# Layer 2 routing: ranks from masked products, a zero fill in 6 KB rows, weights two experts ahead

## The chip, the cores and the metric

The kernel runs on one core of a Trainium2 chip. The metric is the device time of one execution in microseconds. Names of engines in the rows: PE is TensorE's matrix multiply, PEld its weight load, DVE VectorE, ACT ScalarE, POOL GpSimd, SP the engine that here only issues transfers.

## The reference

The program is four layers one after the other on an activation of 8 x 512 tokens by 256 values. Each adds to x a feed-forward layer fed by a recurrent one. Only layer 2's feed-forward part is changed: a mixture of 7 experts, each token sent to its 2 best, each expert with room for 732 of the tokens, taken in order.

```
h = layernorm(x, ln_g, ln_b)
top_vals, top_idx = top_k(h @ Wr, 2); gates = softmax(top_vals)
idx = top_idx.T.reshape(-1)                    # 1st choices of all tokens, then 2nd
onehot = one_hot(idx, 7)
pos = sum(cumsum(onehot, axis=0) * onehot, axis=-1) - 1
keep = pos < CAPACITY                          # computed as 732 rows per expert
xe = zeros((7, CAPACITY, 256)).at[idx, pos].set(h[tok], mode='drop')
ye = (silu(xe @ W1) * (xe @ W3)) @ W2          # per expert; 256 -> 1024 -> 256
out = sum over choices of gate * keep * ye[idx, pos]  + shared expert
```

## The kernel before

Every stage runs between barriers of all engines; inside one, engines are ordered by semaphores only. `l2_ffn` is three blocks, one after the other, in which tokens stand in 32 tiles (`NT`) of 128, that is 8 groups (`GROUPS`) of 4 tiles.

**Routing.** GpSimd clears a tile `zeros`, SP writes it over the whole of `expert_in` (7 x 732 rows of 256 floats, 1 KB each; L1703), and GpSimd waits for that (`zeroed`) before it scatters. Meanwhile VectorE finds the two best experts of each token (L1757, L1760), makes 0/1 `masks`, and TensorE transposes these group by group (L1735), so that a scan along 8192 elements (L1784) can count tokens in order. Counts are transposed back (L1742) and picked out by the masks. From rank and first row of the expert VectorE writes `goes` (L1808), the row a token is sent to, and `comes` (L1810), the row from which it is later fetched. Then it copies indices and rows of a group into `goes_s` and `send`, and GpSimd scatters 128 rows at a time (L1721, 64 times), with two buffers.

**Experts.** For each of 7 experts SP loads 732 rows as a tile of 122 partitions x 6 rows (L1852), w1 and w3 (L1854, L1855), 1 MB each, and w2 (L1858). There is one buffer of each, so those of expert e+1 are asked for once expert e has used them (`ab_pre` for rows, w1 and w3, `y_pre` for w2). TensorE transposes the rows (L1877), VectorE copies them to `rowsT` (L1929), then come 16 steps of `a` and `b` products (L1890) with a sigmoid and two multiplications behind them, and the product with w2 (L1900). ScalarE writes the result to `expert_out`, again as 122 partitions (L1919).

**Combining.** Rows are gathered back by `comes`, weighted by `gate` and added to x. This block is not changed.

The order in each engine is the order of the code. A hardware queue takes SP's transfers in the order of issue. The function is printed here:

Of the kernel before, what the change touches and what calls it, by code (L numbers as in the profile page):

```python
# [14 lines left out]
P = 128  # L15
# [1633 lines left out]
def l2_ffn(nc, sem, xT, ident, hN, scores, out, a):  # L1649
# [14 lines left out]
    with ExitStack() as ctx:  # L1664
# [4 lines left out]
        goes, comes = sb("goes", [P, NT, 2], U32), sb("comes", [P, NT, 2], U32)  # L1669


        with ExitStack() as inner:
# [3 lines left out]
            def ps(n, s):  # L1676
                return inner.enter_context(nc.psum_tensor(f"l2r_ps_{n}", s, F32))

            iota_e, first = sb("iota_e", [P, E8]), sb("first", [P, E8])
            top, idx, idx_f = sb("top", [P, NT, 8]), sb("idx", [P, NT, 8], U32), sb("idx_f", [P, NT, 2])  # L1680
            masks = sb("masks", [P, NT, 2, E8])
            d1, e1, s1 = sb("d1", [P, NT]), sb("e1", [P, NT]), sb("s1", [P, NT])
            one_T = sb("one_T", [E8, 2, B, T])
            count = sb("count", [E8, 2, B, T])
            count_s = sb("count_s", [E8, 2, GROUP])
            pos, base, keep, tmp = (sb(n, [P, NT, 2]) for n in ("pos", "base", "keep", "tmp"))
            prod = sb("prod", [P, TILES, 2, E8])
            goes_s = sb("goes_s", [P, 2, 2 * TILES], U32)
            send = sb("send", [P, 2, TILES, D])
            zeros = sb("zeros", [RP, D])  # L1690
            r_ps, o_ps = ps("r", [P, GROUP]), [ps(f"o{j}", [E8, GROUP]) for j in range(2)]
            names = ("consts", "zeroed", "zero_ready", "exp_in", "expd", "dve_c", "dve_d", "masked", "one_pre",
                     "one_ready", "counted", "cnt_staged", "cnt_pre", "cnt_used", "placed", "passed")
            (consts, zeroed, zero_ready, exp_in, expd, dve_c, dve_d, masked, one_pre, one_ready, counted, cnt_staged,
             cnt_pre, cnt_used, placed, passed) = (sem(f"l2r_{n}") for n in names)

            send_ready, sent = ([sem(f"l2r_{n}{p}") for p in range(2)] for n in ("send_ready", "sent"))
            block = inner.enter_context(nc.Block())

            @block.sync  # L1700
            def _(sp):
                sp.wait_ge(zero_ready, 1)
                sp.dma_start(xe.rearrange("(j p) d -> p j d", p=RP),  # L1703
                             zeros[:].unsqueeze(1).broadcast_to([RP, E * RT, D])).then_inc(zeroed, 16)
                sp.wait_ge(zeroed, 16)

            @block.gpsimd
            def _(pool):
                nc.gpsimd.memset(zeros[:], 0.0).then_inc(zero_ready, 1)
                nc.gpsimd.iota(iota_e[:], pattern=[[1, E8]], base=0, channel_multiplier=0,  # L1710
# [15 lines left out]
                for p in range(2):  # L1726
                    pool.wait_ge(sent[p], GROUPS // 2 * (2 * TILES * 16))
# [733 lines left out]
```

## Time and profile before

| | us |
|---|---|
| median of 3 runs | 5717.36 (5716.53 to 5729.44) |
| the profiled execution's own time | 5721.61 |
| its span, first to last instruction | 5719.9 |
| routing block of layer 2 | 3117.5 to 3317.7 |
| its expert block | 3317.7 to about 3832.8 |
| TensorE busy, whole span | 4727.6 (83%) |
| VectorE, ScalarE, GpSimd busy | 2503.7, 1576.7, 609.6 |

Busy shares are means over stages with different limits. A change to one block is worth what it takes off the chain of waits in that block, since a barrier stands at each end. TensorE's granted clock is given as a share of 2.4 GHz; 0.50 is 1.2 GHz.

### The profile page before, as it was taken

The numbers are of one execution on the slowest core, as the hardware profiler recorded it, in microseconds if no ns is written. First come the engines' busy times: TensorE is split into PE (matmuls) and PEld (weight loads), VectorE is DVE, ScalarE is ACT, GpSimd is POOL, SyncE is SP. The second block draws the span as 40 slices with busy tenths as digits, with TensorE's granted clock in tenths as the row PEclk, the third lists the DMA queues.
The fourth block names the chain that finished last, engine by engine and source line by source line (L and its number), as shares of the span: only waits on it lengthen the run. The fifth ranks groups of instructions, "written<-read, shape, count | busy, mean of one in ns | idle before, by whom it ended". The sixth has DMA issues, their size and how long they took to land. (4 is left out here: it accounts for less than half of the span.)

```text
span 5719.9 us, 207392 instructions
## 1 busy us (share of the span) xinstructions
PE 4727.6 (83%) x84926; PEld 3971.0 (69%) x84934; DVE 2503.7 (44%) x13908; ACT 1576.7 (28%) x9151; POOL 609.6 (11%) x593
## 2 busy tenths in 40 slices
PE   6775568999999998699998269965999999998566
PEld 5774147888888887588886246644888888887233
DVE  1114854455555553244444222225555555555211
ACT  2221222333333332122221011101444444443111
POOL 0000000111111112100010310013000000000144
PEclk6555665899999999699999579985555555555788
DMA  0000010344334445300000122222000000000243
GB/s 35 3 2 17 0 47 3 119 139 137 126 132 147 138 139 180 128 2 2 2 2 10 52 69 65 65 59 86 4 4 4 4 4 4 4 4 4 72 88 75
DMA packets 140979, 311.43 MB, mean 54 GB/s; under 512 B 17508, under 2 KB 109956, under 8 KB 124506
## 3 DMA queue, kind: packets, MB, share of 16 engines
q0 software_dynamic: 41856, 188.63, 10.6%
q1 hardware_dynamic: 93128, 104.96, 5.9%
q8 instruction: 681, 11.16, 0.8%
q10 hardware_dynamic: 5138, 5.25, 0.3%
q14 instruction: 176, 1.44, 0.1%
HBM read 238.61 MB, written 63.71 MB: 53 GB/s over the span
## 5 line engine op out<-in xcount | busy, mean ns | idle before, releaser
L319 PE MATMUL l_ifg<-l_hi,l_wp 128*128 128x8 f16 x12288 | 559.5, 169 | 38.8 <-issue 32.5
L319 PE MATMUL l_ifg<-l_lo,l_wp 128*128 128x8 f16 x12288 | 566.8, 169 | 3.3 <-DVE l_lo L413 3.3
L319 PEld LDWEIGHTS l_ifg<-l_hi,l_wp 128*128 128x128 f16 x12288 | 450.8, 105 | 142.2 <-DVE l_hi L408 104.0
L319 PEld LDWEIGHTS l_ifg<-l_lo,l_wp 128*128 128x128 f16 x12288 | 460.7, 105 | 4.7 <-DVE l_lo L413 4.7
L362 ACT ACTIVATE l_s_if<-l_ifg 128x16 f32<-128x16 f32 x1024 | 189.4, 185 | 698.2 <-PE l_ifg L319 636.1
L1017 PE MATMUL l_ps_h<-l_rowsT,l_wbuf 128*128 128x128 f32 x1920 | 343.3, 298 | 23.3 <-issue 15.6
L397 DVE TENSOR_TENSOR l_fc<-l_s_if,l_cell 128x8 f32<-128x8 f32 x1024 | 172.0, 168 | 395.7 <-ACT l_s_if L362 395.7
L298 PE MATMUL l_ifg<-x_T,l_wx 128*128 (+1 forms) x792 | 302.2, 487 | 21.9 <-DVE l_wx L382 21.9
L1027 PE MATMUL l_ps_y<-l_wbuf,l_hid 128*128 128x256 f32 x960 | 299.4, 408 | 8.0 <-DVE l_y L1233 8.0
L1017 PEld LDWEIGHTS l_ps_h<-l_rowsT,l_wbuf 128*128 128x128 f32 x1920 | 271.3, 196 | 34.4 <-issue 19.7
L118 PE MATMUL l_pre<-l_hi,l_wp 128*128 128x8 f16 x4096 | 196.2, 171 | 105.8 <-ACT l_hi L211 105.8
L1611 DVE TENSOR_TENSOR l_lo<-l_ring,l_hi 128x16 f16<-128x16 f32 x512 | 111.8, 218 | 378.8 <-ACT l_ring L1555 373.6
L118 PEld LDWEIGHTS l_pre<-l_hi,l_wp 128*128 128x128 f16 x4096 | 165.0, 107 | 144.9 <-ACT l_hi L211 138.3
L234 DVE TENSOR_TENSOR l_lo<-l_ring,l_hi 128x16 f16<-128x16 f32 x512 | 89.8, 175 | 397.8 <-ACT l_ring L212 397.8
L319 PE MATMUL l_o<-l_hi,l_wp 128*128 128x8 f16 x4096 | 263.3, 168 | 0.0
L319 PE MATMUL l_o<-l_lo,l_wp 128*128 128x8 f16 x4096 | 263.3, 168 | 0.0
L1315 DVE TENSOR_TENSOR l_rh_hi<-l_r,l_ring 128x16 f16<-128x16 f32 x512 | 90.0, 176 | 370.0 <-ACT l_r L1133 365.5
L1554 ACT ACTIVATE l_hi<-l_ps_pre 128x16 f16<-128x16 f32 x512 | 94.3, 184 | 535.3 <-PE l_ps_pre L118 535.3
L1101 ACT ACTIVATE l_hid<-l_ps_h,l_wbuf 128x128 f32<-128x128 f32 x480 | 176.5, 368 | 205.9 <-PE l_ps_h L1017 181.4
L371 ACT ACTIVATE l_tc<-l_cell 128x8 f32<-128x8 f32 x1024 | 214.3, 209 | 62.0 <-DVE l_cell L402 12.7
L319 PEld LDWEIGHTS l_o<-l_hi,l_wp 128*128 128x128 f16 x4096 | 230.7, 104 | 0.0
L319 PEld LDWEIGHTS l_o<-l_lo,l_wp 128*128 128x128 f16 x4096 | 230.7, 104 | 0.0
(400 smaller groups left out, 11203.2 us busy)
## 6 DMA issues: line engine op xcount, KB each, us to landing
l2e_w<-in_L_ffn_W_dram SPq DMA_DIRECT2D x21, 1024.0 KB, 13.5
l_rows<-l_expert_in SPq DMA_DIRECT2D x120, 128.0 KB
l_expert_out<-l_y SPq DMA_DIRECT2D x120, 128.0 KB
l3e_w<-in_L_ffn_w_dram SPq DMA_DIRECT2D x48, 256.0 KB, 3.5
expert_in<-l2r_zeros SPq DMA_DIRECT2D x1, 5124.0 KB
l2e_rows<-expert_in SPq DMA_DIRECT2D x7, 732.0 KB
expert_out<-l2e_y ACTq DMA_DIRECT2D x7, 732.0 KB
x_T<-in_xT_dram SPq DMA_DIRECT2D x1, 4096.0 KB, 13.4
```

The lines of the kernel that those rows point to most:

```text
L118: last = nc.tensor.matmul(out, w[:, part, k, cols], state[:, k], start=False, stop=True, skip_group_check=True)
L298: nc.tensor.matmul(out, wx[:, k, cols(g, m)], xT[:, k, bass.ds(base, COLS)], start=first, stop=False, skip_group_check=True)
L319: last = nc.tensor.matmul(sums(p, g, m)[:, at:at + B], wp[:, part, k, cols(g, m)], state[j][:, k], start=False, stop=True, skip_group_chec ...
L362: nc.scalar.activation(s_if[m][:], pre_ifg[p][m][:, I_:F_ + 1, at:at + B], ACT.Sigmoid, scale=back).then_inc(if_done[m], 1)
L371: nc.scalar.activation(tc[m][:], cell[m][:], ACT.Tanh).then_inc(tc_done[m], 1)
L397: nc.vector.tensor_tensor(fc[m][:], s_if[m][:, F_], cell[m][:], ALU.mult)
L1017: last = nc.tensor.matmul(h_ps[c % 2][:, 0:P], wbuf[m % 3][:, k * H + c * P:k * H + (c + 1) * P], rowsT[:, m % 2, k, :], start=(k == 0), s ...
L1027: last = nc.tensor.matmul(y_ps[:], hid[:, m % 2, c, :], wbuf[m % 3][:, AT_W2 + c * D:AT_W2 + (c + 1) * D], start=(c == 0), stop=(c == HC - 1))
L1101: nc.scalar.activation(hid[:, m % 2, c, :], h_ps[c % 2][:, 0:P], ACT.Relu, bias=wbuf[m % 3][:, AT_B1 + c:AT_B1 + c + 1]).then_inc(hid_read ...
L1315: nc.vector.tensor_tensor(rh_hi, r[:], prev, ALU.mult).then_inc(rh_hi_ready, 1)
L1554: nc.scalar.activation(hi[:], src, ACT.Tanh, scale=back).then_inc(hi_ready, 1)
L1611: nc.vector.tensor_tensor(lo[:], ring[:, p, :, at:at + B], hi[:], ALU.subtract).then_inc(lo_ready, 1)
```

## The change

The ranks are computed without the transposes: with tokens on partitions, one product of the masks with a 0/1 matrix `same` gives for all tiles the count per batch row, and one with `lower` the count of earlier tokens within the tile. A scan of 512 elements runs over the tiles, two small products carry counts from one batch row to the next, and VectorE puts the rank together. `zeros` is 6 rows wide and `expert_in` is filled with 122 x 7 runs of 6 KB. The scatters read `hN` and `goes` directly, 64 in a row. Weights and rows of the experts have two buffers each; those of experts 0 and 1 (weights) are asked for in the routing block behind the fill, later ones when expert e-2 has used its own. The loops over experts are written out. In the diff "..." marks what is left out.

```diff
+        w1, w3, w2 = sb("w1", [P, 2, KC, F]), sb("w3", [P, 2, KC, F]), sb("w2", [P, 2, FC, D])
+        s_w13, s_w2 = ([sem(f"l2f_{n}{p}") for p in range(2)] for n in ("w13", "w2"))
+
+        def load_w13(sp, e):
+            sp.dma_start(w1[:, e % 2], chunks(W1[e])).then_inc(s_w13[e % 2], 16)
+            sp.dma_start(w3[:, e % 2], chunks(W3[e])).then_inc(s_w13[e % 2], 16)
+
+        def load_w2(sp, e):
+            sp.dma_start(w2[:, e % 2], chunks(W2[e])).then_inc(s_w2[e % 2], 16)
...
-            zeros = sb("zeros", [RP, D])
...
+            zeros = sb("zeros", [RP, RT * D])
...
-                sp.dma_start(xe.rearrange("(j p) d -> p j d", p=RP),
-                             zeros[:].unsqueeze(1).broadcast_to([RP, E * RT, D])).then_inc(zeroed, 16)
+                sp.dma_start(xe.rearrange("(e p t) d -> p e (t d)", p=RP, t=RT),
+                             zeros[:].unsqueeze(1).broadcast_to([RP, E, RT * D])).then_inc(zeroed, 16)
+                for e in range(2):
+                    load_w13(sp, e)
+                    load_w2(sp, e)
                 sp.wait_ge(zeroed, 16)
...
                 nc.gpsimd.memset(zeros[:], 0.0).then_inc(zero_ready, 1)
+                nc.gpsimd.memset(ones[:], 1.0).then_inc(consts, 1)
...
                 pool.wait_ge(zeroed, 16)
-                with pool.Fori(0, GROUPS // 2) as i:
-                    for p in range(2):
-                        pool.wait_ge(send_ready[p], i + 1)
-                        carry(pool, passed)
-                        for t in range(TILES):
-                            for j in range(2):
-                                nc.gpsimd.indirect_dma_start(
-                                    out=xe, out_offset=bass.IndirectOffsetOnAxis(
-                                        ap=goes_s[:, p, 2 * t + j:2 * t + j + 1], axis=0),
-                                    in_=send[:, p, t, :], in_offset=None, bounds_check=ROWS - 1,
-                                    oob_is_err=False).then_inc(sent[p], 16)
-                for p in range(2):
-                    pool.wait_ge(sent[p], GROUPS // 2 * (2 * TILES * 16))
+                pool.wait_ge(placed, 1)
+                carry(pool, passed)
+                for t in range(NT):
+                    for j in range(2):
+                        nc.gpsimd.indirect_dma_start(
+                            out=xe, out_offset=bass.IndirectOffsetOnAxis(ap=goes[:, t, j:j + 1], axis=0),
+                            in_=hN[:, t, :], in_offset=None, bounds_check=ROWS - 1,
+                            oob_is_err=False).then_inc(sent, 16)
+                pool.wait_ge(sent, NT * 2 * 16)
...
-                with pe.Fori(0, GROUPS) as g:
-                    pe.wait_ge(masked, g + 1)
-                    for j in range(2):
-                        for t in range(TILES):
-                            last = nc.tensor.transpose(o_ps[j][:, t * P:(t + 1) * P],
-                                                       prod[:, t, j, :], ident[:])
-                    last.then_inc(one_pre, 1)
-                with pe.Fori(0, GROUPS) as g:
-                    pe.wait_ge(cnt_staged, g + 1)
-                    for t in range(TILES):
-                        for j in range(2):
-                            last = nc.tensor.matmul(r_ps[:, (2 * t + j) * E8:(2 * t + j + 1) * E8],
-                                                    count_s[:, j, t * P:(t + 1) * P], ident[0:E8, 0:E8],
-                                                    start=True, stop=True)
-                    last.then_inc(cnt_pre, 1)
+                m = masks.rearrange("p t j e -> p (t j e)")
+                pe.wait_ge(masked, 1)
+                nc.tensor.matmul(t_ps[:], same.rearrange("p t b -> p (t b)"), m, start=True, stop=True)
+                nc.tensor.matmul(r_ps[:], lower.rearrange("p t b -> p (t b)"), m, start=True,
+                                 stop=True).then_inc(ranked, 1)
+                pe.wait_ge(of_b_ready, 1)
+                nc.tensor.matmul(b_ps[:, 0, :], earlier[:], of_b[:], start=True, stop=True)
+                nc.tensor.matmul(b_ps[:, 1, :], every[:], of_b[:], start=True, stop=True).then_inc(b_pre, 1)
...
-                with dve.Fori(0, GROUPS) as g:
-                    nc.vector.tensor_copy(prod[:], masks[:, bass.ds(g * TILES, TILES)]).then_inc(masked, 1)
...
-                nc.vector.tensor_tensor_scan(count.rearrange("e j b t -> e (j b t)"), one_row, one_row, 0.0,
-                                             ALU.add, ALU.max).then_inc(counted, 1)
...
+                dve.wait_ge(ranked, 1)
+                ch.link(nc.vector.tensor_copy(tot[:], t_ps[:].rearrange("p (t r) -> p r t", r=JE)))
+                flat = tot.rearrange("p r t -> p (r t)")
+                ch.link(nc.vector.tensor_tensor_scan(run.rearrange("p r t -> p (r t)"), flat, flat, 0.0,
+                                                     ALU.add, ALU.max))
+                ch.link(nc.vector.tensor_tensor(before[:], run[:], tot[:], ALU.subtract))
+                nc.vector.tensor_tensor(of_b[:], run[:, :, NT - 1], before[:, :, 0],
+                                        ALU.subtract).then_inc(of_b_ready, 1)
...
+                ch.link(nc.vector.tensor_tensor(base_b[:], b_ps[:, 0, :], before[:, :, 0], ALU.subtract))
+                ch.link(nc.vector.tensor_tensor(base_b[:, E8:], b_ps[:, 1, 0:E8], base_b[:, E8:], ALU.add))
+                ch.link(nc.vector.tensor_tensor(off[:], before[:], along(base_b[:], NT), ALU.add))
+                ch.link(nc.vector.tensor_tensor(pos_e[:], r_ps[:].rearrange("p (t r) -> p t r", r=JE),
+                                                off.rearrange("p r t -> p t r"), ALU.add))
+                ch.link(nc.vector.tensor_tensor(base_in, base_in, m, ALU.mult))
+                ch.link(nc.vector.tensor_reduce(pos.rearrange("p t j -> p (t j)"), base_in, AX_X, ALU.add))
...
-                def fill(p, g):
-                    nc.vector.tensor_copy(goes_s[:, p], goes[:, bass.ds(g * TILES, TILES), :].rearrange(
-                        "p t j -> p (t j)")).then_inc(placed, 1)
-                    dve.wait_ge(placed, g + 1)
-                    nc.vector.tensor_copy(send[:, p], hN[:, bass.ds(g * TILES, TILES), :]).then_inc(send_ready[p], 1)
-
-                for p in range(2):
-                    fill(p, p)
-                with dve.Fori(0, GROUPS // 2 - 1) as i:
-                    for p in range(2):
-                        dve.wait_ge(sent[p], i * (2 * TILES * 16) + 2 * TILES * 16)
-                        fill(p, i * 2 + (p + 2))
...
-            w1, w3, w2 = sb("w1", [P, KC, F]), sb("w3", [P, KC, F]), sb("w2", [P, FC, D])
-            rows, rowsT = sb("rows", [RP, RT, D]), sb("rowsT", [P, KC, CAP])
+            rows, rowsT = sb("rows", [RP, 2, RT, D]), sb("rowsT", [P, KC, CAP])
...
-                def load_up(e):
-                    sp.dma_start(rows[:], xe[bass.ds(e * CAP, CAP), :].rearrange("(t p) d -> p t d", p=RP)
-                                 ).then_inc(s_rows, 16)
-                    sp.dma_start(w1[:], W1[bass.ds(e, 1)].rearrange("e (k p) n -> p (e k) n", p=P)).then_inc(s_w13, 16)
-                    sp.dma_start(w3[:], W3[bass.ds(e, 1)].rearrange("e (k p) n -> p (e k) n", p=P)).then_inc(s_w13, 16)
-
-                def load_down(e):
-                    sp.dma_start(w2[:], W2[bass.ds(e, 1)].rearrange("e (k p) n -> p (e k) n", p=P)).then_inc(s_w2, 16)
-
-                load_up(0)
-                load_down(0)
-                with sp.Fori(0, E - 1) as e:
-                    sp.wait_ge(ab_pre, e * UP + UP)
-                    load_up(e + 1)
-                    sp.wait_ge(y_pre, e * RT + RT)
-                    load_down(e + 1)
+                for e in range(E):
+                    if e >= 2:
+                        sp.wait_ge(ab_pre, (e - 1) * UP)
+                    sp.dma_start(rows[:, e % 2], xe[e * CAP:(e + 1) * CAP, :].rearrange("(t p) d -> p t d", p=RP)
+                                 ).then_inc(s_rows[e % 2], 16)
+                    if e >= 2:
+                        load_w13(sp, e)
+                        sp.wait_ge(y_pre, (e - 1) * RT)
+                        load_w2(sp, e)
...
-                with pe.Fori(0, E) as e:
-                    pe.wait_ge(s_rows, e * 16 + 16)
+                for e in range(E):
+                    pe.wait_ge(s_rows[e % 2], e // 2 * 16 + 16)
...
-                    pe.wait_ge(s_w13, e * 32 + 32)
+                    pe.wait_ge(s_w13[e % 2], e // 2 * 32 + 32)
...
-                    pe.wait_ge(s_w2, e * 16 + 16)
+                    pe.wait_ge(s_w2[e % 2], e // 2 * 16 + 16)
```

The first place is SP's queue through the routing block and the start of the expert block. `l2r_zeroed` is the end of the fill. Before:

```order
L1703 DMA expert_in<-l2r_zeros 122x42x256 [waits l2r_zero_ready]
L1672 UNCONDITIONAL_BRANCH [waits l2r_zeroed]
L1849 UNCONDITIONAL_BRANCH [waits barrier_Pool_Activation_PE_DVE_SP_release]
L1852 DMA l2e_rows<-expert_in 122x6x256
L1854 DMA l2e_w<-in_L_ffn_W_dram 128x2x1024
L1855 DMA l2e_w<-in_L_ffn_W_dram 128x2x1024
L1858 DMA l2e_w<-in_L_ffn_W_dram 128x8x256
```

and the repeated part of its loop over the experts:

```order
L1852 ISA [waits l2e_ab_pre]
L1852 DMA l2e_rows<-expert_in 122x6x256
L1854 ISA
L1854 DMA l2e_w<-in_L_ffn_W_dram 128x2x1024
L1855 DMA l2e_w<-in_L_ffn_W_dram 128x2x1024
L1865 ISA
L1858 DMA l2e_w<-in_L_ffn_W_dram 128x8x256 [waits l2e_y_pre]
```

After:

```order
L1711 DMA expert_in<-l2r_zeros 122x7x1536 [waits l2r_zero_ready]
L1674 DMA l2f_w<-in_L_ffn_W_dram 128x2x1024
L1675 DMA l2f_w<-in_L_ffn_W_dram 128x2x1024
L1678 DMA l2f_w<-in_L_ffn_W_dram 128x8x256
L1674 DMA l2f_w<-in_L_ffn_W_dram 128x2x1024
L1675 DMA l2f_w<-in_L_ffn_W_dram 128x2x1024
L1678 DMA l2f_w<-in_L_ffn_W_dram 128x8x256
L1681 UNCONDITIONAL_BRANCH [waits l2r_zeroed]
L1839 UNCONDITIONAL_BRANCH [waits barrier_Pool_Activation_PE_DVE_SP_release]
L1844 DMA l2e_rows<-expert_in 122x6x256 x2
```

Six weight loads have moved from the expert block to a place behind the fill and ahead of SP's wait for it, and the loads of rows, two at first, have none of them in front. The third rows wait for `ab_pre`, as before, but of expert 0.

The second place is TensorE at the start of an expert: transposes of the rows, then the first products with w1 and w3 (`l2e_w`, `l2f_w`). Before, in the loop (`l2e_w13` is the landing of w1 and w3):

```order
L1876 ISA
L1877 MATMUL l2e_ps_t<-ident,l2e_rows 128x122 [waits l2e_rowsT]
L1877 MATMUL l2e_ps_t<-ident,l2e_rows 128x122 x2
L1876 REGISTER_ALU
L1877 MATMUL l2e_ps_t<-ident,l2e_rows 128x122 [waits l2e_rowsT]
L1877 MATMUL l2e_ps_t<-ident,l2e_rows 128x122 x2
L1881 REGISTER_ALU
L1882 ISA [waits l2e_rowsT]
L1890 MATMUL l2e_ps_a<-l2e_rowsT,l2e_w 128x366 [waits l2e_w13]
L1890 MATMUL l2e_ps_a<-l2e_rowsT,l2e_w 128x366
```

After, at expert 1, where `l2f_w131` is the landing of w1 and w3 in the second buffer:

```order
L1860 MATMUL l2e_ps_t<-ident,l2e_rows 128x122 [waits l2e_rows1]
L1860 MATMUL l2e_ps_t<-ident,l2e_rows 128x122 x5
L1860 MATMUL l2e_ps_t<-ident,l2e_rows 128x122 [waits l2e_rowsT]
L1860 MATMUL l2e_ps_t<-ident,l2e_rows 128x122 x2
L1860 MATMUL l2e_ps_t<-ident,l2e_rows 128x122 [waits l2e_rowsT]
L1860 MATMUL l2e_ps_t<-ident,l2e_rows 128x122 x2
L1873 MATMUL l2e_ps_a<-l2e_rowsT,l2f_w 128x366 [waits l2f_w131,l2e_rowsT]
L1873 MATMUL l2e_ps_a<-l2e_rowsT,l2f_w 128x366
L1873 MATMUL l2e_ps_b<-l2e_rowsT,l2f_w 128x366 x2
```

The matrix work and its order are the same; the wait for the weights is on a load asked for one expert earlier.

## Rows read from the trace of the kernel before

**Rows 1.** Waits of 3117 to 3340: who for whom, total us, times, longest.
```profile
POOL expert_in L1721 <- issue: 130.0, 64, 110.8
```

**Rows 2.** Timeline of the routing stage: start us, us, engine, line, operation, [idle before].
```profile
3117.55 0.31 POOL L1709 MEMSET l2r_zeros<- 122x256 f32 x1 [34.18 <-POOLq L2382]
3117.89 0.35 SPq L1703 DMA_DIRECT2D expert_in<-l2r_zeros  x1
...
3155.05 17.21 DVE L1784 TENSOR_TENSOR_SCAN l2r_count<-l2r_one_T 8x8192 f32<-8x8192 f32 x1
...
3217.47 0.69 DVE L1802 TENSOR_TENSOR l2r_masks<-l2r_masks,l2r_first 128x512 f32<-128x512 f32 x1
...
3219.86 0.22 DVE L1808 TENSOR_TENSOR l2f_goes<-l2r_tmp,l2r_base 128x64 uint32<-128x64 f32 x1
...
3228.87 1.20 POOL L1721 DMA_INDIRECT expert_in<-l2r_send,l2r_goes_s  x1 [110.81 <-issue]
...
3309.87 0.97 POOL L1721 DMA_INDIRECT expert_in<-l2r_send,l2r_goes_s  x1 [0.30 <-issue]
```

**Rows 3.** Timeline of the start of the expert stage.
```profile
3317.78 0.26 SPq L1852 DMA_DIRECT2D l2e_rows<-expert_in  x1
...
3318.09 12.87 SPq L1854 DMA_DIRECT2D l2e_w<-in_L_ffn_W_dram  x1
...
3339.56 2.99 PE L1877 MATMUL l2e_ps_t<-ident,l2e_rows 122*128 122x122 f32 x12 [122.88 <-DMA l2e_rows<-expert_in]
...
3341.98 1.15 DVE L1929 COPY l2e_rowsT<-l2e_ps_t 128x366 f32<-128x366 f32 x2 [0.36 <-PE l2e_ps_t L1877]
...
3344.42 2.81 PE L1890 MATMUL l2e_ps_a<-l2e_rowsT,l2e_w 128*128 128x366 f32 x4 [1.87 <-DMA l2e_w<-in_L_ffn_W_dram]
```

**Rows 4.** Timeline at three changes of expert.
```profile
3409.38 0.98 PE L1877 MATMUL l2e_ps_t<-ident,l2e_rows 122*128 122x122 f32 x6 [0.32 <-DVE l2e_rowsT L1929]
3409.95 0.99 DVE L1929 COPY l2e_rowsT<-l2e_ps_t 128x366 f32<-128x366 f32 x2 [0.18 <-PE l2e_ps_t L1877]
3412.47 2.70 PE L1890 MATMUL l2e_ps_a<-l2e_rowsT,l2e_w 128*128 128x366 f32 x4 [2.10 <-DMA l2e_w<-in_L_ffn_W_dram]
...
3480.38 2.36 PE L1890 MATMUL l2e_ps_a<-l2e_rowsT,l2e_w 128*128 128x366 f32 x4 [1.91 <-DMA l2e_w<-in_L_ffn_W_dram]
...
3616.21 1.50 PE L1890 MATMUL l2e_ps_a<-l2e_rowsT,l2e_w 128*128 128x366 f32 x4 [1.79 <-DMA l2e_w<-in_L_ffn_W_dram]
```

**Rows 5.** Stretches: us, busy (count) PE PEld DVE ACT POOL, PEclk, DMA, GB/s.
```profile
3412.40:3416.40 4.00, 3.93 (x7) 2.27 (x8) 0.00 (x0) 0.00 (x0) 0.00 (x0) 0.57 0.29 98
...
3480.40:3548.40 68.00, 63.86 (x236) 43.96 (x236) 19.24 (x36) 9.93 (x22) 0.00 (x0) 0.97 0.24 69
...
3616.20:3682.50 66.30, 62.19 (x237) 43.19 (x237) 19.24 (x36) 9.93 (x22) 0.00 (x0) 1.00 0.25 72
```

**Rows 6.** DMA queues, 3120 to 3228, the fill: packets, MB, share of 16 engines.
```profile
q1 hardware_dynamic: 5067, 5.19, 13.5%
```

**Rows 7.** DMA queues, 779 to 793, layer 1's fill over 128 partitions.
```profile
q1 hardware_dynamic: 4847, 4.60, 96.3%
```

**Rows 8.** DMA queues, 3816 to 3831, the last write of expert_out.
```profile
q10 hardware_dynamic: 692, 0.71, 13.5%
```

**Rows 9.** DMA queues, 2 to 14, the load of x in 16 KB rows.
```profile
q1 hardware_dynamic: 265, 4.08, 83.1%
```

**Rows 10.** Groups by line, GpSimd: a wide memset; busy us, mean ns, idle before.
```profile
L2108 POOL MEMSET l3r_wg_pad<- 128x2048 f32 x1 | 1.8, 1794 | 0.0
```

**Rows 11.** DMA queues, 3332 to 3340, weights beside the end of the rows.
```profile
q1 hardware_dynamic: 713, 2.09, 98.2%
```

**Rows 12.** Groups by line, TensorE, of 3317 to 3830.
```profile
L1890 PE MATMUL l2e_ps_a<-l2e_rowsT,l2e_w 128*128 128x366 f32 x448 | 163.2, 488 | 13.7 <-DMA l2e_w<-in_L_ffn_W_dram 13.7
...
L1900 PE MATMUL l2e_ps_y<-l2e_w,l2e_hid 128*122 128x256 f32 x672 | 146.7, 380 | 12.6 <-DVE l2e_hid L1938 12.6
```

**Rows 13.** Groups by line, TensorE's weight loads in layer 1's experts.
```profile
L1017 PEld LDWEIGHTS l_ps_h<-l_rowsT,l_wbuf 128*128 128x128 f32 x1920 | 271.3, 196 | 34.4 <-issue 19.7 <-DVE l_rowsT L1226 9.9
```

More of the change, by code:

```diff
@@ L1677, in ps @@
                 return inner.enter_context(nc.psum_tensor(f"l2r_ps_{n}", s, F32))
+            JE = 2 * E8
             iota_e, first = sb("iota_e", [P, E8]), sb("first", [P, E8])
+            ones, later, row_b = sb("ones", [P, P]), sb("later", [P, P]), sb("row_b", [P, B])
+            same, lower, b_lower, b_first = (sb(n, s) for n, s in (("same", [P, P // B, B]), ("lower", [P, P // B, B]),
+                                                                   ("b_lower", [P, B]), ("b_first", [P, 1])))
+            every, earlier = sb("every", [P, P]), sb("earlier", [P, P])
             top, idx, idx_f = sb("top", [P, NT, 8]), sb("idx", [P, NT, 8], U32), sb("idx_f", [P, NT, 2])
@@ L1755, in _ @@
                 ch = Chain(dve, dve_c)
+                dve.wait_ge(consts, 6)
+                nc.vector.tensor_reduce(row_b[:], ident.rearrange("p (t b) -> p b t", b=B), AX_X, ALU.add)
+                nc.vector.tensor_copy(earlier.rearrange("p (t b) -> p t b", b=B), spread(b_lower[:], P // B))
+                ch.link(nc.vector.tensor_copy(every[:], b_first[:, 0:1].broadcast_to([P, P])))
+                ch.link(nc.vector.tensor_copy(same[:], spread(row_b[:], P // B)))
+                ch.link(nc.vector.tensor_tensor(lower[:], same[:], later.rearrange("p (t b) -> p t b", b=B), ALU.mult))
+                carry(dve, passed_d)
                 for t in range(NT):
@@ L1841, in l2_ffn @@
             y_ps = [ps(f"y{j}", [RP, D]) for j in range(2)]
[L1842 to L1843 removed]
+            names = ("turned", "rowsT", "ab_pre", "sig", "silu", "hid", "y_pre", "y_done", "y_out")
+            (turned, rowsT_ready, ab_pre, sig_ready, silu_done, hid_ready, y_pre, y_done,
              y_out) = (sem(f"l2e_{n}") for n in names)
[L1845 removed]
+            s_rows = [sem(f"l2e_rows{p}") for p in range(2)]
             block = inner.enter_context(nc.Block())
@@ L1907, in _ @@
                 act.nop().then_inc(y_out, 16)
-                with act.Fori(0, E) as e:
+                for e in range(E):
                     for f in range(FC):
@@ L1924, in _ @@
             def _(dve):
-                with dve.Fori(0, E) as e:
+                for e in range(E):
                     for k in range(KC):
```

80 lines of the change are left out of this document (29 added, 51 removed).

## Prediction

> **What bounds the kernel now.** I first read the page for the stage, then the busy time by stage, then the waits and the timeline of the layer 2 stages, because the kernel is a chain of stages between barriers and the change touches two of them. The routing stage begins at 3117.6 us. What ends its first part is not the ranking: GpSimd stands 110.8 us before its first scatter [rows 1], and what it stands for is the zero fill of `expert_in`, issued at 3117.89 and over at 3228.87, while VectorE wrote `goes` at 3219.86 [rows 2], 9 us before that. Then come 64 scatters, from 3228.87 to 3310.8, one every (3309.87 - 3228.87) / 63 = 1.29 us, bound by GpSimd's own issue of 0.97 us and 0.3 us between [rows 2]. The expert stage follows: rows and weights of expert 0 are loaded in the open, then TensorE works in periods of 66 to 68 us, with one wait for weights at each change of expert [rows 3 to 5].
>
> The question is therefore what bounds the fill. It moves 5067 packets in 108 us and the 16 DMA engines are 13.5% busy [rows 6], which is two engines' worth (2/16 = 12.5%). Its rows are 1 KB, but the row size is not what holds it: layer 1's fill, also 1 KB rows from a tile of zeros, but over 128 partitions, keeps the engines 96.3% busy and moves 4.60 MB in 14 us [rows 7]. What the slow transfers share is their 122 partitions: the write of `expert_out`, 122 partitions too, also shows 13.5% [rows 8]. The new fill has 7 rows of 6 KB from each of the same 122 partitions, so I expect two engines again.
>
> The Trainium skill (DMA: Bandwidth & Descriptors, section "Why a DMA increments its semaphore by 16 and not by 1") says a DMA is spread over the largest number of engines up to 16 that divides the slowest dimension of both sides; 122 = 2 x 61 gives two, before and after. The trace agrees with its 13.5%.
>
> **The fill.** Engine time per 1 KB packet is 0.135 x 16 x 108 / 5067 = 46.0 ns [rows 6]. For the load of x, whose packets are 16 KB, an engine moves 4.08 MB / (0.831 x 16 x 12 us) = 25.6 GB/s, or 641 ns a packet [rows 9]. A line between them gives 46 + 595 x 5/15 = 244 ns for 6 KB, so a KB costs 40.7 instead of 46.0 ns, a factor of 0.885. The fill takes 5124 packets x 108 / 5067 = 109.2 us of data and 1.8 us around it (111.0 from issue to GpSimd's start). The new data time is 96.6, a gain of 12.6 us; the bounds are none (the 1 KB price) and 14 (the 16 KB price).
>
> The Trainium skill (same page, section "Why small descriptors are slow (HBM only)") has a fixed 3 cycles for each packet beside one for each 32 bytes; my estimate from it is 195 cycles against 6 x 35, a factor of 0.93. That would be a gain of about 8 us in place of 12.6, and a total near 5695. No row here shows a packet of 6 KB.
>
> Against this stand two costs. The memset of `zeros` is six times as wide and stands ahead of the issue: 0.31 us for 256 columns [rows 2], 1.79 for 2048 [rows 10], so about 1.4 for 1536, +1.1 us. And SP now queues six weight loads (6 MB) behind the fill. SP's queue shows how this goes: the load of w1 behind expert 0's rows sat 12.87 us in its issue [rows 3], until most of the rows' 732 packets were through. It returned 13.2 us after the rows' issue; at 21.3 ns each, some 560 to 620 packets were done and 60 to 85 were left per engine. The first weights will thus start when the fill has as many left, some 20 us of 6 KB packets. What follows slows the rest: expert 0's rows should take 732 x 21.3 ns + 1.8 = 17.4 us, but TensorE could start only after 21.8 (3317.78 to 3339.56), 4.4 us late, while the weights kept all engines 98.2% busy [rows 3, 11]. The fill's tail is longer and more weights follow, so I take 6 us; bounds are 0 (the weights are held until the fill is through) and 20 (the whole tail at half speed). Fill: +1.1 - 12.6 + 6 = **-5.5 us**.
>
> **The ranking.** Eight loop turns of transposes, a scan of 8192 elements (17.21 us) and eight turns of matmuls go. In their place stand four matmuls, one scan of 512 (17.21/16 = 1.1 us), some nine operations on 128x512 at 0.69, and small ones at 0.2 [rows 2]. With the unchanged top-2 search of 7 us and the masks that GpSimd makes, that is about 25 us in place of 102. I cost this at nothing: the fill hides it. Even the old chain (102.3 us from the stage's start to `goes`) would still just fit under the new fill (about 105). If the cover were gone (a fill on 16 engines), the chain of 25 us would be what is left.
>
> **The scatters.** Still 64, now from `hN` and `goes` directly. VectorE's copies into `send`, and the waits for `sent`, were never waited for by GpSimd: of its 130.0 us of gaps 110.8 are the fill, and 19.2 / 63 = 0.3 us are left for each [rows 1]. The weights still under way use the DMA engines; the issue that sets the pace is GpSimd's 0.97 us. Nothing gained or lost, 82 us.
>
> **Expert 0.** Its weights are in. The rows come alone, at 17.4 instead of 21.8 us: 4.4. After the transposes the last copy ends at 3343.13, and TensorE waited until 3344.42 for weights [rows 3]: 1.2 more. **-5.6 us.** If weights were still arriving, this would be zero; they have the 82 us of the scatters.
>
> **The six changes of expert.** The waits for weights are 13.7 us in all, 1.9 of them at expert 0 [rows 3, 12]. Rows and weights of the next expert now arrive a period ahead. What is late next is the copy of `rowsT`, which ends 0.6 us after the last transpose (3410.94 against 3410.36) [rows 4]. So 11.8 - 6 x 0.6 = **-8.1 us**.
>
> **The clock.** After five of the six waits the granted clock falls from 2.4 GHz for some 3.4 us: 0.57 in the stretch from 3412.4, and 0.97 against 1.00 over whole periods [rows 5]. The period without a fall is 66.30, those with one about 68.0: 1.65 us each. The one wait without a fall was 1.79 us, and the seven waits of 1.80 for `hid` (12.6 in all) are followed by none; the shortest with a fall was 1.91 [rows 4, 12]. With 0.6 us left I expect none. **-8.2 us**; the bounds are 0 and 8.2.
>
> **Unrolling.** The three engines' expert loops are written out, with the same work in the same order. Layer 1's long bodies show what instruction supply costs: 19.7 us of issue over 1920 weight loads [rows 13], 10 ns each, present in the loops too. Taken as zero.
>
> **Sum.** 5.5 + 5.6 + 8.1 + 8.2 = 27.4 us. The profiled execution took 5721.6 with a span of 5719.9; the median is 5717.4, so the profiled one would go to 5694 and the median to **5690 us**.
>
> **Rivals.**
> 1. *The fill uses all 16 engines.* For it speaks that the destination's rows and loops have changed shape (122x7x1536 for 122x42x256). Against it: every 122-partition transfer in the trace runs at two engines' worth, and the 122 is kept. Then 5.25 MB at layer 1's pace (4.60 MB in 14 us) is 16 us, 19 with memset and landing; the ranking, about 25 to 27 us, becomes the bound. Scatters would start 84 us earlier: 84 + 21.9 = 106, **5611 us**.
> 2. *The tail is stretched and the clock still falls.* The weight loads cost the fill its 20 us and the falls stay: 27.4 - 14 - 8.2 = 5 us gained, **5712**, within 0.3%. For it: the rows of expert 0 did slow down by more than the fraction they had left.
> 3. *Slower: written-out code starves TensorE.* Each expert's code is now fetched new instead of looping. Sign changes at 27.4 / 7 = 3.9 us per expert; two exposed fetches of about 3 us in each, 42 us in all, would give **5732**. Against it: layer 1's 10 ns per load.
>
> **How the numbers follow.** 0.3% is 17 us, about what a measurement of this kernel tells from no change. The forecast, a gain of 17 to 45 us: 0.75. Rival 1: 0.08. Gain under 17 (rival 2 or parts of it) or loss under 17: 0.14. Rival 3: 0.03. The range 5670 to 5708 takes the forecast and about half of rival 2's share; it leaves out rival 1. Faster 0.83, same 0.14, slower 0.03.
>
> **What would show it.** The fill's stretch with about 13% busy engines and GpSimd's first scatter at 3220 to 3228; `goes` ready near 3143 and then idle; first scatter to last still 82 us; TensorE starting 17.4 us after the rows' issue; no wait on weights; periods of 64.9 us with the clock at 1.00. The forecast fails if the fill's engine share is above 20%, if the tail behind it stretches by over 15 us, or if TensorE shows issue time at each expert.

## The result: twice the gain that was forecast

| | before | after |
|---|---|---|
| median (4 runs each), us | 5716.94 (5712.66 to 5729.44) | 5662.39 (5657.28 to 5664.05) |
| ratio, 95% interval | | 0.9899 [0.9882, 0.9917] |
| the profiled execution, its span, us | 5721.61, 5719.9 | 5664.05, 5662.1 |

The change gained 54.6 us. The prediction had 27.4, with 5670 as its lower end. I cut the two profiled executions at the same events and let each piece have its length, since everything ahead of the changed stages differs by a few us from run to run (4.4 us here; the routing stage began between 3114.4 and 3123.7 in the runs of this study).

| piece | before | after | difference |
|---|---|---|---|
| routing stage's start to the first scatter | 111.3 | 102.5 | -8.8 |
| first scatter to the issue of expert 0's rows | 88.9 | 88.6 | -0.3 |
| to expert 0's first product | 26.6 | 22.0 | -4.6 |
| to expert 6's first product | 405.9 | 392.5 | -13.4 |
| to layer 3's first recurrent weight load | 203.9 | 201.5 | -2.4 |
| **layer 3's recurrent loop** | 1314.0 | 1284.8 | **-29.2** |
| what follows | 451.7 | 448.3 | -3.4 |
| ahead of routing | 3117.5 | 3121.9 | +4.4 |

The first five rows are what the prediction spoke of: 29.5 us against its 27.4. The piece behind the loop takes 447 to 453 us over the traces of this study, so its 3.4 us are no more than runs differ by. Over half of the whole gain is elsewhere, in a loop of another layer whose code the diff does not touch.

**The routing stage.** From the timeline of the kernel after (start us, us, engine, line, operation, [idle before]), the queue of SP, GpSimd's first scatter and TensorE's first work, to be held against [rows 2, 3]:

```profile
3123.34 0.32 SPq L1711 DMA_DIRECT2D expert_in<-l2r_zeros  x1
3123.71 81.52 SPq L1674 DMA_DIRECT2D l2f_w<-in_L_ffn_W_dram  x1
3205.28 4.06 SPq L1675 DMA_DIRECT2D l2f_w<-in_L_ffn_W_dram  x1
...
3224.47 1.20 POOL L1738 DMA_INDIRECT expert_in<-h_rows,l2f_goes  x1 [100.29 <-DMA expert_in<-l2r_zeros]
...
3313.03 12.81 SPq L1844 DMA_DIRECT2D l2e_rows<-expert_in  x2
...
3331.44 2.98 PE L1860 MATMUL l2e_ps_t<-ident,l2e_rows 122*128 122x122 f32 x12 [190.10 <-DMA l2e_rows<-expert_in]
3335.06 2.81 PE L1873 MATMUL l2e_ps_a<-l2e_rowsT,l2f_w 128*128 128x366 f32 x4 [0.63 <-DVE l2e_rowsT L1912]
```

The fill still bounds the stage: 101.1 us from its issue to GpSimd's start, against 111.0. VectorE wrote `goes` 24 us into the stage:

```profile
3145.96 0.22 DVE L1811 TENSOR_TENSOR l2f_goes<-l2r_tmp,l2r_base 128x64 uint32<-128x64 f32 x1
```

so 78 us of the quicker ranking lie under the fill. The waits (who for whom, total, times, longest) answer to [rows 1]; the scatters' own pace did not change:

```profile
POOL expert_in L1738 <- DMA expert_in<-l2r_zeros: 100.3, 1, 100.3
...
POOL expert_in L1738 <- issue: 19.2, 63, 0.3
```

The DMA queues over 3126 to 3200, when only the fill ran, still show two engines' worth, as [rows 6] did (packets, MB, share of 16 engines):

```profile
q1 hardware_dynamic: 639, 3.93, 12.7%
```

**The experts.** Stretches of the kernel after (us, busy and count of each engine, granted clock, DMA share, GB/s), the first 4 us of expert 0, the rest of its period from 3338, and two whole periods, beside [rows 5]:

```profile
3335.00:3339.00 4.00, 3.94 (x7) 2.31 (x8) 0.01 (x1) 0.00 (x0) 0.00 (x0) 0.50 0.14 46
```
```profile
3338.00:3402.80 64.80, 62.10 (x232) 42.80 (x230) 19.24 (x36) 9.93 (x22) 0.00 (x0) 0.98 0.20 55
3402.80:3467.70 64.90, 62.18 (x236) 43.18 (x236) 19.20 (x37) 9.94 (x22) 0.00 (x0) 1.00 0.24 72
...
3597.60:3662.50 64.90, 62.19 (x236) 43.18 (x236) 19.20 (x37) 9.93 (x22) 0.00 (x0) 1.00 0.25 72
```

No wait for weights is left and the clock stays at 2.4 GHz from the second period on. The groups by line of TensorE say it in one row; the 13.7 us behind DMA of [rows 12] have become 4.4 behind the copy of `rowsT`:

```profile
L1873 PE MATMUL l2e_ps_a<-l2e_rowsT,l2f_w 128*128 128x366 f32 x448 | 158.5, 476 | 4.4 <-DVE l2e_rowsT L1912 4.4
```

**Layer 3.** This is the piece that the prediction missed. The costliest group of the page of before, its first line, and the same group after (busy us, mean ns | idle before, releaser):

```profile
L319 PE MATMUL l_ifg<-l_hi,l_wp 128*128 128x8 f16 x12288 | 559.5, 169 | 38.8 <-issue 32.5
```
```profile
L319 PE MATMUL l_ifg<-l_hi,l_wp 128*128 128x8 f16 x12288 | 560.1, 169 | 9.3 <-DVE l_hi L408 8.6
```

Same count, same mean, but 32.5 us in which TensorE waited for nothing that the profile shows are gone. The waits within the loop, of before, say how it is spread: 15 times, and the loop (L308, two pieces of 16 steps a turn) has 16 turns and so 15 returns.

```profile
PEld l_ifg L319 <- issue: 38.0, 15, 3.0
PE l_ifg L319 <- issue: 32.5, 15, 2.6
```

The clock is not the cause: both loops ran at 0.50, and TensorE was busy 1271.93 and 1270.77 us.

```profile
3954.20:5268.30 1314.10, 1271.93 (x34030) 1167.18 (x34028) 766.27 (x6163) 575.54 (x4090) 0.00 (x0) 0.50 0.02 4
```
```profile
3929.00:5213.90 1284.90, 1270.77 (x34028) 1167.49 (x34026) 765.07 (x6163) 574.95 (x4089) 0.00 (x0) 0.50 0.02 4
```

One such return, from the timeline of TensorE's weight loads in before: the last load of the turn's output gate, and then 2.63 us of nothing at the head of the next turn.

```profile
4033.82 0.15 PEld L301 LDWEIGHTS l_o<-l_ones,l_b 96*128 96x128 bf16 x1
4036.60 0.40 PEld L319 LDWEIGHTS l_ifg<-l_hi,l_wp 128*128 128x128 f16 x12 [2.63 <-issue]
```

The trace also says what the engine stood for. A DMA queue of its own carries instructions, in packets of 16 KB. Over the loop (packets, MB, share of 16 engines) it moved 15 packets more in before than in after, one for each return:

```profile
q8 instruction: 286, 4.69, 1.4%
```
```profile
q8 instruction: 271, 4.44, 1.4%
```

In one turn of the loop, before from 4036.6 to 4118.8 and after from 4009.23 to 4089.53, these are 18 and 17:

```profile
q8 instruction: 18, 0.29, 1.4%
```
```profile
q8 instruction: 17, 0.28, 1.5%
```

Every other trace of this study fits one of the two: 286 packets where the loop stalls, 271 where it does not (table below).

### The profile page after: what moved, and what is told of

Its sections match the earlier page's. It is cut to its first block and busy times, and to the rows that moved or that the text cites. A ratio compares the mean times of both kernels' runs of the same rounds, so it can differ in the third digit from the quotient of the medians.

```text
span 5662.1 us, 206200 instructions
## 1 busy us (share of the span) xinstructions
PE 4689.1 (83%) x84750; PEld 3939.6 (70%) x84750; DVE 2461.6 (43%) x13849; ACT 1576.1 (28%) x9151; POOL 611.1 (11%) x597
## 5 line engine op out<-in xcount | busy, mean ns | idle before, releaser
L319 PE MATMUL l_ifg<-l_lo,l_wp 128*128 128x8 f16 x12288 | 568.2, 169 | 4.8 <-DVE l_lo L413 3.7
L319 PE MATMUL l_ifg<-l_hi,l_wp 128*128 128x8 f16 x12288 | 560.1, 169 | 9.3 <-DVE l_hi L408 8.6
L319 PEld LDWEIGHTS l_ifg<-l_hi,l_wp 128*128 128x128 f16 x12288 | 451.6, 105 | 109.9 <-DVE l_hi L408 109.9
L319 PEld LDWEIGHTS l_ifg<-l_lo,l_wp 128*128 128x128 f16 x12288 | 461.6, 105 | 7.5 <-DVE l_lo L413 6.8
L319 PE MATMUL l_o<-l_lo,l_wp 128*128 128x8 f16 x4096 | 263.3, 168 | 0.0
L319 PE MATMUL l_o<-l_hi,l_wp 128*128 128x8 f16 x4096 | 263.3, 168 | 0.0
L319 PEld LDWEIGHTS l_o<-l_lo,l_wp 128*128 128x128 f16 x4096 | 230.7, 104 | 0.0
L319 PEld LDWEIGHTS l_o<-l_hi,l_wp 128*128 128x128 f16 x4096 | 230.7, 104 | 0.0
```

What stands on the lines that cost most here:

```text
L319: last = nc.tensor.matmul(sums(p, g, m)[:, at:at + B], wp[:, part, k, cols(g, m)], state[j][:, k], start=False, stop=True, skip_group_chec ...
```

## The experiments

The theory: what changed for layer 3 is only where its loop stands in TensorE's program. Written-out experts make the program ahead of it longer, by my count by 2776 instructions, and at the new place the engine has the code of the loop's head when it jumps back. The Trainium skill (Runtime: NRT & Kernel Launch, section "Instruction fetch mechanics") says that an engine's instructions come in blocks of 256, fetched ahead in sequence only, and that a taken branch to a block that is not at hand stalls for a fetch. The trace of before agrees with a stall of 2.6 us at each return; a body of 4295 instructions, by the same count, is 16.8 such blocks. If so, what matters is the loop's start by its remainder modulo 256. I count a product as two instructions (weight load and product) and an fp32 one, which the trace shows doubled, as four. The rivals: layer 2's new code leaves some other state behind (queues, GpSimd), or the runs differ by accident. The pads below write semaphore increments that nobody waits for into TensorE's program, as many as a run's name says (160 in the lines shown).

### Place of the loop, first attempt

```diff
+        padding = sem("l3_padding")
...
+            for _ in range(160):
+                carry(pe, padding)
             pe.wait_ge(scaled, 1)
```

**before_pad160**, the kernel before with this.

> The kernel before, with 160 increments of an unused semaphore written into TensorE's code ahead of layer 3's loop; nothing else is changed. Its loop then begins at the same place within 256 instructions as in the changed kernel (117 instead of 213). Theory of place (the loop of layer 3 paid 2.5 us of issue at each turn because of where its code lies): the 2.5 us stalls go, the loop takes some 29 us less (1285 instead of 1314), the kernel about 5688. Rival (the stalls hang on something else that the change brought, such as transfers, the clock or the phase of the stages): no change, 5717 plus some 3 us for the increments.

Measured: 5735.1 us, ratio 1.0015 [1.0006, 1.0024]; loop 1317.3 us. The stalls stayed, but moved: ten weight loads into the turn instead of at its head.

```profile
4044.83 0.36 PEld L322 LDWEIGHTS l_ifg<-l_hi,l_wp 128*128 128x128 f16 x10 [0.17 <-DVE l_hi L411]
4047.76 0.13 PEld L322 LDWEIGHTS l_ifg<-l_hi,l_wp 128*128 128x128 f16 x2 [2.56 <-issue]
```

Neither theory as written holds: place matters (the stall moved), but this place does not free the loop. The remainder in the expectation came from a wrong count, two instructions for every product; with four for an fp32 one the pad led to remainder 185 and not to that of the kernel after, 241.

**after_pad96**, the kernel after with 96 increments.

> The changed kernel, with 96 increments of an unused semaphore ahead of layer 3's loop in TensorE's code, so that the loop begins at 213 within 256 instructions, as it did before the change. Theory of place: the stalls of about 2.5 us a turn come back, the loop takes 1314 us again, the kernel about 5662 + 29 = 5691, close to the 5690 of the prediction. Rival (something else in the change cured the stalls): 5662 to 5665.

Measured: 5700.07 us, ratio 0.9953 [0.9939, 0.9967], 31 us above the kernel after by the ratios; loop 1322.5. The stalls are back, at the head and a second one at the output gate's products:

```profile
L322 PE MATMUL l_ifg<-l_hi,l_wp 128*128 128x8 f16 x12288 | 560.2, 169 | 28.3 <-issue 24.9 <-DVE l_hi L411 3.1
L322 PE MATMUL l_o<-l_hi,l_wp 128*128 128x8 f16 x4096 | 265.0, 168 | 18.9 <-issue 18.9
```

Nothing but the increments, and with them the place, differs from the kernel after, whose layer 2 is all there. The rival of another state is excluded here.

### The fill on all engines

```diff
-                sp.dma_start(xe.rearrange("(e p t) d -> p e (t d)", p=RP, t=RT),
-                             zeros[:].unsqueeze(1).broadcast_to([RP, E, RT * D])).then_inc(zeroed, 16)
+                fill_to = xe.rearrange("(e p t) d -> p e (t d)", p=RP, t=RT)
+                for ps_ in (slice(0, 112), slice(112, RP)):
+                    sp.dma_start(fill_to[ps_], zeros[ps_].unsqueeze(1).broadcast_to(
+                        [ps_.stop - ps_.start, E, RT * D])).then_inc(zeroed, 16)
```

**after_fill112**: the fill of the kernel after as 112 and 10 partitions.

> The changed kernel with its zero fill issued as two transfers, one over partitions 0 to 111 and one over 112 to 121. Same bytes, same 6 KB runs. Theory (a transfer runs on as many engines, up to 16, as divide its 122 partitions, so 2): 112 = 7 x 16 partitions run on 16 engines, the fill takes 15 to 20 us in place of 101, the first scatter is released by the ranking, which ends at about 3146, some 78 us earlier than 3224, and the kernel comes to about 5585. Rival (the fill is held by its writes to memory or by its source in one partition after the other): 5655 to 5665, engines still 13% busy.

Measured: 5584.31 us, ratio 0.9755 [0.9742, 0.9768]. From 3119 to 3126, behind the issue, the DMA engines stood at 94.7% (fill and first weights), and the ranking is now what GpSimd waits for:

```profile
q1 hardware_dynamic: 367, 2.25, 94.7%
```
```profile
3142.43 1.20 POOL L1740 DMA_INDIRECT expert_in<-h_rows,l2f_goes  x1 [22.98 <-DVE l2f_goes L1813]
```

The scatters start 25.2 us into the stage instead of 102.5. This is the cover of 78 us that the ranking had been given at nothing for.

**before_fill112**: the same split in the kernel before.

> The kernel before with its zero fill (still 1 KB rows) issued as two transfers of 112 and 10 partitions. Theory (two engines by the 122 partitions; the old ranking stood 7 us behind the fill's end): the fill is over in some 20 us, and the scatters start when the old ranking and the copy into send are done, at about 3222 instead of 3229, so 5710, a gain of 7 us and no more. It would show what the new ranking is worth only when the fill is gone. Rival (fill not bound by its engines): 5717.

Measured: 5717.43 us, ratio 0.9986 [0.9977, 0.9995], some 8 us. GpSimd waited 104.7 us for VectorE, the old ranking. So neither the quick fill nor the quick ranking is worth much alone; together they take 77 + 9 us off the stage (25.2 us to the first scatter in place of 111.3).

### Parts of the change

**after_w_late**: the six weight loads are asked for after SP's wait for the fill.

```diff
-                for e in range(2):
-                    load_w13(sp, e)
-                    load_w2(sp, e)
                 sp.wait_ge(zeroed, 16)
+                for e in range(2):
+                    load_w13(sp, e)
+                    load_w2(sp, e)
```

> The changed kernel with the six weight loads of the routing block issued after SP has waited for the zero fill, not behind it in the queue. Theory (the loads put about 3 us on the fill's tail: 101.1 us measured against 98.4 worked out for the fill alone): the fill takes 98 to 99 us, the kernel 2 to 3 us less than 5662. My term in the prediction was 6 us. Rival (the loads cost the fill nothing): no change. The loads still have the 82 us of the scatters to land in.

Measured: 5665.91 us, ratio 0.9906 [0.9891, 0.9921]; no difference to the kernel after. The fill took 101.1 us with the loads behind it and 101.1 without (issue at 3124.39, GpSimd at 3225.51):

```profile
3124.39 0.32 SPq L1711 DMA_DIRECT2D expert_in<-l2r_zeros  x1
3224.54 0.39 SPq L1674 DMA_DIRECT2D l2f_w<-in_L_ffn_W_dram  x1
```
```profile
3225.51 1.20 POOL L1738 DMA_INDIRECT expert_in<-h_rows,l2f_goes  x1 [100.27 <-DMA expert_in<-l2r_zeros]
```

**routing_only_p**: the new routing stage with the old expert block, and 34 increments that put the loop near its old place (remainder 17).

> The new routing block (ranks, 6 KB fill, scatters from the rows) with the expert block as it was before: one buffer, weights asked for in the expert block. 34 semaphore increments keep layer 3's loop at 213 within 256 instructions, as before. Theory: the fill gains 10 to 12 us less 1 for the memset, nothing else: about 5707. Rival (the shorter ranking itself is worth something on the path): below 5700.

Measured: 5705.61 us, ratio 0.9975 [0.9966, 0.9984], 14 us. In its trace the stage's start to the first scatter is 102.6, 8.7 less than before; the loop of layer 3 took 1311.9.

**experts_only_p**: the old routing stage with the new expert block, the first weights asked for in the expert block, and 62 increments (remainder 89).

> The routing block as before, with the new expert block: two buffers for rows and weights, code written out; the weights of experts 0 and 1 are asked for at the start of the expert block, since they do not fit beside the old ranking. 62 semaphore increments keep layer 3's loop at 213 within 256 instructions. Theory: the six waits for weights (8 us) and the falls of the clock (8 us) go, expert 0 is as before: 5717 - 16 = 5701. Rival (code written out starves TensorE): 5717 or more. Rival (the clock falls all the same): 5709.

Measured: 5713.34 us, ratio 0.9985 [0.9976, 0.9994], 9 us, where 16 were expected. The missing part is in layer 3 again: the loop took 1325.3, 11 more than before, with both stalls of after_pad96. The experts' stretch did what was expected: 391.1 us from the first product to that of expert 6, against 405.9, and no wait for weights:

```profile
3733.60 1.50 PE L1895 MATMUL l2e_ps_a<-l2e_rowsT,l2e_w 128*128 128x366 f32 x4 [0.63 <-DVE l2e_rowsT L1934]
```

Up to that product, counted from the stage's start, the two halves give 8.3 and 15.0 us. The whole change gives 27.1; the rest is expert 0, whose weights can be early only with both halves.

### Place of the loop, with the right count

**before_pad216**: 216 increments ahead of the loop, remainder 241 as in the kernel after.

> The kernel before with 216 semaphore increments ahead of layer 3's recurrent loop in TensorE's program. Counted with four instructions for an fp32 product, this puts the loop's start at the same remainder by 256 as in the kernel after (241). Place theory: TensorE's 15 stalls of about 2.5 us are gone, the loop takes about 1285 us instead of 1314, and the increments themselves cost some 13 us ahead of it (160 of them cost 9 to 11): about 16 us below the kernel before, near 5706. Rival, that something in the changed layer 2 other than its length frees the loop: the loop stays at about 1314 and the kernel is some 13 us slower than before.

Measured: 5702.29 us, ratio 0.9963 [0.9951, 0.9975], 21 us. The stalls are gone and the loop takes 1278.0 us:

```profile
L322 PE MATMUL l_ifg<-l_hi,l_wp 128*128 128x8 f16 x12288 | 560.6, 169 | 6.8 <-DVE l_hi L411 5.8
```

Layer 2 is the old one throughout, and the queue of instructions moved 271 packets over the loop, as in the kernel after. So the place is the cause, whatever layer 2 does. What the increments cost is in the one wait ahead of the loop, 38.87 us where before had 21.93; against before_pad160 (30.30) 56 more took 8.57 us, 0.153 us each.

**before_idle216**: the same increments at the start of TensorE's program for the experts.

```diff
             @block.tensor
             def _(pe):
+                for _ in range(216):
+                    carry(pe, padding)
```

> The kernel before with the same 216 increments, but at the start of TensorE's program for the experts of layer 2, where it waits some 100 us for rows anyway. Place theory: the loop of layer 3 takes about 1285 us and the increments cost nothing: about 29 us below the kernel before, near 5693, with no line of the computation changed. Rival: no change in the loop and no change in the time.

Measured: 5701.91 us, ratio 0.9963 [0.995, 0.9977]. The loop again took 1278.0. The increments were not free, because the barrier ahead of the block leaves only the landing of the rows to hide them, not the whole wait: 33 us of increments against some 20.

```profile
PE l2e_ps_t L1879 <- issue: 134.6, 1, 134.6
```

In before that wait was 122.9 and ended with the rows.

**after_pad40**: the kernel after at remainder 25, the place of before.

> The kernel after with 40 increments ahead of the loop, which puts its start at remainder 25, that of the kernel before. Place theory: TensorE waits about 2.5 us at each of the 15 back edges, at the head of the body as before, the loop takes about 1314 us, and the kernel is 29 + 3 us slower than after, near 5695. Rival, a stall that any padding brings: about as in the run with 96 (a second stall at the products of the output gate, loop 1322). Rival, no influence: loop 1285, about 5665.

Measured: 5691.38 us, ratio 0.9945 [0.9932, 0.9959], 26 us above the kernel after; loop 1310.7. The stall is that of before in size and place:

```profile
4006.64 0.40 PEld L322 LDWEIGHTS l_ifg<-l_hi,l_wp 128*128 128x128 f16 x12 [2.55 <-issue]
4088.80 0.39 PEld L322 LDWEIGHTS l_ifg<-l_hi,l_wp 128*128 128x128 f16 x12 [2.65 <-issue]
```

**after_pad24**: remainder 9.

> The kernel after with 24 increments, remainder 9. Judged by where the stalls stood in the other runs, the back edge is then the last instruction of its block of 256 rather than 24 ahead of that end. Place theory: no stall at the head, loop near 1285, and the kernel 2 us slower than after, about 5665. Were the stalls to grow evenly with the shift, they would be 24/40 of those of the run with 40: loop near 1302, about 5681.

Measured: 5695.24 us, ratio 0.995 [0.9936, 0.9963]; loop 1316.4. Both numbers of the expectation failed: the stalls are not gone, and not smaller either but the longest of all, 3.0 us each on average. The moment is not the cause: this loop began at 3929.07 us of its execution, that of the kernel after, without stalls, at 3929.00.

```profile
PEld l_ifg L322 <- issue: 45.2, 15, 3.4
```

```profile
4094.37 0.40 PEld L322 LDWEIGHTS l_ifg<-l_hi,l_wp 128*128 128x128 f16 x12 [3.17 <-issue]
```

All runs by the loop's start, as counted:

| remainder | kernels | loop, us | stall at a return, weight loads, mean us | packets of instructions |
|---|---|---|---|---|
| 9 | after_pad24 | 1316.4 | 3.0 at the head | 286 |
| 17 | routing_only_p | 1311.9 | 2.9 at the head | 286 |
| 25 | before; before_fill112; after_pad40 | 1314.0; 1316.7; 1310.7 | 2.5; 2.7; 2.6 at the head | 286 |
| 81 | after_pad96 | 1322.5 | 2.0 at the head, 1.3 at the output gate | 286 |
| 89 | experts_only_p | 1325.3 | 2.0 at the head, 1.6 at the output gate | 286 |
| 185 | before_pad160 | 1317.3 | 2.5 behind ten weight loads | 286 |
| 241 | after; after_fill112; after_w_late; after_split_all | 1284.8; 1285.3; 1283.4; 1284.1 | none | 271 |
| 241 | before_pad216; before_idle216 | 1278.0; 1278.0 | none | 271 |

### The version that beats both

**after_split_all**: besides the fill, the loads of rows and the writes of `expert_out` are split in 112 and 10 partitions, in the same way.

> The changed kernel with three transfers issued in two parts of 112 and 10 partitions: the zero fill, the rows of each expert and the write of each expert's result. Theory of the engines: beside the fill's 78 us, expert 0's rows land in some 5 us instead of 18 and the last write in some 4 instead of 17: about 5585 - 25 = 5560. Rival (only the fill is held by its engines, loads are held by their 1 KB rows): 5585.

Measured: 5561.64 us, ratio 0.972 [0.9707, 0.9734]. Rows issued at 3228.67 were at TensorE 5.9 us later, where they took 18.4:

```profile
3234.53 2.99 PE L1863 MATMUL l2e_ps_t<-ident,l2e_rows 122*128 122x122 f32 x12 [100.28 <-DMA l2e_rows<-expert_in]
```

## Why the prediction was wrong

- **Unrolling, "Taken as zero".** This is the step that failed. It asked what written-out code costs in the changed blocks and took the price from layer 1's weight loads [rows 13]. There the answer was right: over the expert stage TensorE's weight loads for w1 and w3 stood 2.5 us in issue (1.4 and 1.1), where before had 9.0 (5.9 and 3.1). It did not ask what a longer program does to the loops behind it. The first line of the profile page's fifth part had the term, 32.5 us of issue at L319; I left it unread because the line is in layer 3. The code moved and 29.2 us went with the stalls. With the loop put back to its old place (after_pad40) the ratio is 0.9945, a gain of 31 us beside the 27.4 forecast; that this is so near owes something to the errors of the fill, below, which partly cancel. A forecast could not have said which way: of the seven places measured one has no stall, and at six the loop takes 1311 to 1325. Before was at one of the six, so a move could gain 29 us or lose 11, and a rival of that size was missing. What "no change" around a changed block means was not bounded.
- **The fill, -5.5 us.** Measured -8.8. The bound of two engines was right (12.7%). The memset cost 1.1, as said. The 6 KB runs gained 9.9 and not 12.6: the fill's 99.3 us of data are 0.91 of the old 109.2, not 0.885. By the Trainium skill (DMA: Bandwidth & Descriptors, section "Why small descriptors are slow (HBM only)") the estimate was a factor of 0.93 and 8 us, about as near from the other side. And the 6 us for the weights behind the fill were nothing, by after_w_late. Two sizes were wrong and partly cancelled.
- **The ranking** ended 24 us into the stage (25 said), wholly hidden; before_fill112 and after_fill112 show the cover from both sides. **The scatters** kept their 0.3 us gaps.
- **Expert 0, -5.6 us.** Measured -4.6. No wait for weights is left; the rows needed 18.4 us and not 17.4.
- **The changes of expert and the clock, -16.3 us.** Up to expert 6's first product 13.4 were gained, and 2.4 behind it, where the last of the five falls had been. Waits of 0.63 us, periods of 64.9 and the clock at 1.00 came as said. The first period is the exception, 67.7: it begins at 1.2 GHz behind the idle time of TensorE in the routing stage, in both kernels (granted clock 0.50 over its first 4 us in the kernel after, 0.58 in before).
- **The rivals.** The fill on 16 engines did not come by itself, but its price was right: 78 us once 122 became 112 and 10. The falls of the clock did not stay. "Written-out code starves TensorE" had the right resource, instruction supply, at the wrong place and with the sign turned.

What stays open: which places are free of stalls. Remainders 9 and 241 are 24 instructions apart, and the rule I drew from the places of the stalls (a return late in its block is free) failed at 9. The packets suggest another, which no run here tests: a body of 16.8 blocks touches 17 or 18 of them by its place, and 17 and 18 are what a turn fetched without and with stalls. The period of 256 is not tight either: the two pairs below would fit a period of 128 as well. Also open are the 7 us between the loop of before_pad216 (1278.0) and that of after (1284.8), both without stalls: 2.8 of them are waits for `l_hi` (5.8 and 8.6 in the rows above) and 2.9 TensorE's busy time (1267.9 and 1270.8), but why these differ is not shown.

## What to carry to other kernels

Read the issue column of the costliest groups of the whole page before costing a change, also of the groups that the change does not touch: a loop behind the edited code that waits for instructions at each return is a term with two signs, and an edit ahead of it that adds or takes instructions can change it. When a change gains or loses more than its blocks show, cut both traces at the same events first, then shift the loop with idle instructions to see whether its place is the cause. A transfer at an eighth of the DMA engines is a matter of its partition count: change that first, since here the size of its rows was worth 10 us and the count 77, until the ranking became the bound.

## What the runs showed of the hardware

- The same loop body takes 1278 to 1325 us by its place in TensorE's program; the engine's busy time in it is 1268 to 1272 us in every trace. In the stalling ones the instruction queue moved 286 packets of 16 KB, in the others 271. Places that are a multiple of 256 instructions apart behaved alike: before and after_pad40 (2816 apart) both stall by about 2.6 us at the head, after and before_pad216 (2560 apart) not at all. This agrees with the block of 256 instructions that the Trainium skill states (Runtime: NRT & Kernel Launch, section "Instruction fetch mechanics").
- A semaphore increment on TensorE took 0.153 us in a row of many (56 more of them, 8.57 us).
- Weights that moved at up to 323 GB/s did not slow the tail of a fill that ran on two engines' worth: over 3123 to 3225 of the kernel after (GB/s of 40 slices; the fill alone makes 53) the burst near the end is the weights, and the fill ended as it did without them.

```profile
GB/s 29 53 51 51 53 55 53 53 53 55 53 53 53 53 53 53 53 53 53 53 53 53 55 53 53 53 55 53 53 53 53 53 143 323 286 265 322 59 53 52
```

- SP stood 81.5 us in the issue of one weight load behind that fill, though no data tie the two, and came free 19 us before the fill ended (3205.3, first scatter at 3224.5). With the split fill the longest such issue in the stage was 16.8 us.
